# Fewer groups of value products, and causal masks written with the mask held instead of the selector

## What was changed

Three things. The value products of a step are in six groups and not eight: units 1 and 2 are one group, units 7 and 8 another, and in the order string a step has six p. Three groups, not four, are done a step later; of the places of the value products only that of unit 1 moves, from after eleven score units to after fourteen. The masks of the score units now hold the mask triangle as weights and stream 64 one-hot columns, twice; before they held the selector and streamed 64 and then 128 columns of the mask; they stand behind all parts of a unit. And one of the nine maxima banks of a head, that of the blocks (1, 0) and (5, 1), is masked on TensorE by two more matmuls of 128 columns, so that VectorE takes it in one plain reduction of 512 columns instead of two masked passes of 256.

```diff
-PV_GROUPS = ((0,), (1,), (2,), (3,), (4, 5), (6,), (7,), (8,))
+PV_GROUPS = ((0,), (1, 2), (3,), (4, 5), (6,), (7, 8))
...
-ORDER, PV_LATE = "xxpxxxpxxxppxxxppxxxpxxxpx", 4
+ORDER, PV_LATE = "xxpxxxpxxxpxxxpxxxpxxxpx", 3
...
+EQUAL_UNITS = ((1, 0), (5, 1))
+TENSOR_MASKED = (EQUAL_UNITS,)
...
-        pick = fixed("pick", [P, 2, P], BF16)
+        pick = fixed("pick", [P, 2, HALF_P], BF16)
...
+        later_keys = (hide[:, HALF_P:3 * HALF_P], hide[:, 0:2 * HALF_P])
+        sooner_queries = (hide[:, 3 * HALF_P:5 * HALF_P], hide[:, 2 * HALF_P:4 * HALF_P])
...
+                if units == EQUAL_UNITS and units in TENSOR_MASKED:
+                    places = row_max[t % 2][:].rearrange("p c h q -> p (c h q)")
+                    first, second = (c * 2 * QB + h * QB + qb for qb, c in units)
+                    nc.vector.tensor_reduce(places[:, first:second + 1:second - first],
+                                            src.rearrange("p (k n) -> p k n", k=2), AX.X, ALU.max)\
+                        .then_inc(max_taken, 1)
+                    return
...
+            def hide_keys(t, n, half):
+
+                h, units = 1 - n % 2, MAX_BESIDE[n // 2]
+                to = max_ps[((t - LEAD_STEPS) * UNITS + n) % MAX_BANKS]
+                rows, end = slice(h * HALF_P, (h + 1) * HALF_P), max_width(*units[0])
+                w, at = BLK - end, BLK - end - P + half * HALF_P
+                both = to.rearrange("p (a n) -> p a n", n=w)[:, end // w - 1:end // w + 1, at:at + HALF_P]
+                mm = nc.tensor.matmul(both, sooner_queries[half][rows, :], pick[rows, :, :],
+                                      start=False, stop=half == 1)
+                if half == 1:
+                    mm.then_inc(max_scores, 1)
...
-                    if cut:
-                        for half, (cols, of) in enumerate(((slice(0, HALF_P), slice(0, HALF_P)),
-                                                           (slice(0, P), slice(HALF_P, HALF_P + P)))):
-                            for h in heads:
-                                rows = slice(h * HALF_P, (h + 1) * HALF_P)
-                                mm = nc.tensor.matmul(to[h][:, cols], pick[rows, half, :], hide_q[rows, of],
-                                                      start=False, stop=half == 1)
-                                if last and half == 1:
-                                    mm.then_inc(st_scores, 1)
+                for half in range(2):
+                    for part in cuts:
+                        at = at_columns(unit, part) + half * HALF_P
+                        for h in heads:
+                            rows = slice(h * HALF_P, (h + 1) * HALF_P)
+                            mm = nc.tensor.matmul(scores_bank(t, 2 * own + h)[:, at:at + HALF_P],
+                                                  later_keys[half][rows, :], pick[rows, 0, :],
+                                                  start=False, stop=half == 1)
+                            if half == 1:
+                                mm.then_inc(st_scores, 1)
+                    if beside in TENSOR_MASKED:
+                        hide_keys(t + 2, 2 * own + heads[0], half)
```

More of the change, by code:

```diff
@@ L68 @@
 EVENTS = len(MAX_UNITS)
-MAX_BESIDE = (((3, 0),), ((1, 0), (5, 1)), ((4, 0),), ((5, 0),), ((0, 0), (6, 1)), ((7, 1),), ((2, 0), (4, 1)),
+MAX_BESIDE = (((3, 0),), ((1, 0), (5, 1)), ((4, 0),), ((5, 0),), ((6, 1), (0, 0)), ((7, 1),), ((2, 0), (4, 1)),
               ((7, 0),), ((6, 0),))
+EQUAL_UNITS = ((1, 0), (5, 1))
+TENSOR_MASKED = (EQUAL_UNITS,)
 TURN_AT = 4
 FIRST_TURN_AT = 3
-MASKS_MADE = 3 + 1 + 2 * 4
+MASKS_MADE = 3 + 1 + 2 * (2 + 3)
 MAX_BANKS = 4
@@ L104 @@
 assert sorted(unit for units in MAX_BESIDE for unit in units) == sorted(MAX_ORDER)
-PV_GROUPS = ((0,), (1,), (2,), (3,), (4, 5), (6,), (7,), (8,))
+PV_GROUPS = ((0,), (1, 2), (3,), (4, 5), (6,), (7, 8))
 PV_STEP = len(PV_GROUPS)
-NX_GROUPS = 4
+NX_GROUPS = 3
 COPY_AT = 8
-ORDER, PV_LATE = "xxpxxxpxxxppxxxppxxxpxxxpx", 4
+ORDER, PV_LATE = "xxpxxxpxxxpxxxpxxxpxxxpx", 3
+QUARTERS = ((0,), (1, 2), (3,))
 assert sorted(MAX_ORDER) == [(qb, c) for qb in range(QB) for c in range(qb // 4 + 1)]
-assert PV_LATE == KT and PV_GROUPS[:NX_GROUPS] == ((0,), (1,), (2,), (3,))
+assert len(QUARTERS) == PV_LATE and sum(PV_GROUPS[:NX_GROUPS], ()) == tuple(range(KT))
 assert ORDER.count("x") == UNITS and ORDER.count("p") == PV_STEP
@@ L210, in layer_kernel @@
         m_turn = [fixed(f"m_turn{r}", [P, 32]) for r in range(2)]
-        pick = fixed("pick", [P, 2, P], BF16)
+        pick = fixed("pick", [P, 2, HALF_P], BF16)
         later = fixed("later", [P, BLK], BF16)
-        hide_q = fixed("hide_q", [P, HALF_P + P], BF16)
+        hide = fixed("hide", [P, 5 * HALF_P], BF16)
+        later_keys = (hide[:, HALF_P:3 * HALF_P], hide[:, 0:2 * HALF_P])
+        sooner_queries = (hide[:, 3 * HALF_P:5 * HALF_P], hide[:, 2 * HALF_P:4 * HALF_P])
         SUMS = HEADS * SEQ // P
@@ L685, in _ @@
             make(nc.gpsimd.memset(later[:], 0.0))
-            make(nc.gpsimd.memset(hide_q[:], 0.0))
+            make(nc.gpsimd.memset(hide[:], 0.0))
             pool.wait_ge(small_made, 3)
@@ L699, in _ @@
                         out=pick[own, part, :], in_=pick[own, part, :], compare_op=ALU.not_equal, fill=1.0,
-                        base=part * HALF_P, pattern=[[-1, P]], channel_multiplier=1))
+                        base=0, pattern=[[-1, HALF_P]], channel_multiplier=1))
                 make(nc.gpsimd.affine_select(
-                    out=hide_q[own, 0:HALF_P], in_=hide_q[own, 0:HALF_P], compare_op=ALU.is_ge, fill=MASKED,
-                    base=0, pattern=[[1, HALF_P]], channel_multiplier=-1))
+                    out=hide[own, HALF_P:2 * HALF_P], in_=hide[own, HALF_P:2 * HALF_P], compare_op=ALU.is_ge,
+                    fill=MASKED, base=0, pattern=[[-1, HALF_P]], channel_multiplier=1))
+                make(nc.gpsimd.memset(hide[own, 2 * HALF_P:3 * HALF_P], MASKED))
                 make(nc.gpsimd.affine_select(
-                    out=hide_q[own, HALF_P:], in_=hide_q[own, HALF_P:], compare_op=ALU.is_ge, fill=MASKED,
-                    base=-HALF_P, pattern=[[1, P]], channel_multiplier=-1))
+                    out=hide[own, 3 * HALF_P:4 * HALF_P], in_=hide[own, 3 * HALF_P:4 * HALF_P], compare_op=ALU.is_ge,
+                    fill=MASKED, base=0, pattern=[[1, HALF_P]], channel_multiplier=-1))
             def values_of(t, j):
@@ L1085, in maxima @@
                 dve.wait_ge(max_scores, done + 1)
-                for k, (qb, c) in enumerate(MAX_BESIDE[n // 2]):
+                units = MAX_BESIDE[n // 2]
+                if units == EQUAL_UNITS and units in TENSOR_MASKED:
[5 more added lines that the diff above has]
+                    return
+                for k, (qb, c) in enumerate(units):
                     at, w = max_columns(n // 2, k), max_width(qb, c)
-                    ins = maximum_of(src[:, at:at + w], w, c == qb // 4, own[:, c, h, qb:qb + 1])
+                    ins = maximum_of(src[:, at:at + w], w, c == qb // 4 and units not in TENSOR_MASKED,
+                                     own[:, c, h, qb:qb + 1])
                 ins.then_inc(max_taken, 1)
@@ L1437, in max_scores_beside @@
                 (qb, c), at = MAX_BESIDE[n // 2][k], max_columns(n // 2, k)
-                w = max_width(qb, c)
+                w, masked = max_width(qb, c), MAX_BESIDE[n // 2] in TENSOR_MASKED
                 mm = nc.tensor.matmul(to[:, at:at + w], q_st[s][rows, qb * P:(qb + 1) * P],
-                                      k_st[s][rows, c * BLK:c * BLK + w], start=True, stop=True)
-                if at + w == BLK:
+                                      k_st[s][rows, c * BLK:c * BLK + w], start=k == 0 or not masked, stop=not masked)
+                if at + w == BLK and not masked:
+                    mm.then_inc(max_scores, 1)
[8 more added lines that the diff above has]
+                if half == 1:
                     mm.then_inc(max_scores, 1)
@@ L1446, in st_scores_of @@
                 s, unit = j % SLOTS, ST_UNITS[own]
+                cuts = [part for part, (kb, q0, _) in enumerate(unit) if kb == q0]
+                beside = MAX_BESIDE[own] if maxima else ()
                 for part, (kb, q0, blocks) in enumerate(unit):
-                    at, cut, last = at_columns(unit, part), kb == q0, part == len(unit) - 1
+                    at, last = at_columns(unit, part), part == len(unit) - 1
                     to = {h: scores_bank(t, 2 * own + h)[:, at:at + blocks * P] for h in heads}
@@ L1457, in st_scores_of @@
                         mm = nc.tensor.matmul(to[h], k_st[s][rows, kb * P:(kb + 1) * P],
-                                              q_st[s][rows, q0 * P:(q0 + blocks) * P], start=True, stop=not cut)
-                        if last and not cut:
+                                              q_st[s][rows, q0 * P:(q0 + blocks) * P],
+                                              start=part == 0, stop=last and not cuts)
```

(22 more changed lines are left out.)

## What the kernel has to compute

```python
scores = jnp.einsum('bqhd,bkhd->bhqk', xq, xk) * scale
causal = jnp.tril(jnp.ones((T, T), dtype=bool))
scores = jnp.where(causal[None, None], scores, NEG_INF)
probs = jax.nn.softmax(scores.astype(jnp.float32), axis=-1).astype(xq.dtype)
out = jnp.einsum('bhqk,bkhd->bqhd', probs, xv).reshape(B, T, C)
```

## Where the time went without the edit

| | before |
|---|---|
| median of 3 runs | 1072.02 us (1068.88 to 1072.4) |
| the profiled execution's own time | 1069.68 us |
| its span | 1067.6 us |
| PE busy / DVE busy / ACT busy, share of the span | 99% / 72% / 47% |
| chain that ended last, PE's share | 92% |
| of it: feed-forward products L1348 | 54% |
| values L1494 / scores L1457 / maxima scores L1439 / masks L1469 | 15% / 12% / 6% / 3% |
| stretch 220 to 300 us: PE / DVE / ACT busy | 80.00 / 79.58 / 65.86 of 80 us |

### Profiler output for the unedited kernel

One profiled execution on the slowest core, in us unless ns is written; L12 is line 12 of the kernel. 1 busy time (PEld: TensorE's weight loads), 2 busy tenths in 40 slices (PEclk: granted clock), 3 DMA queues, 4 the chain that ended last, 5 costly groups with the idle time before them and its releaser, 6 DMA issues.

```text
span 1067.6 us, 22660 instructions
## 1 busy us (share of the span) xinstructions
PE 1052.0 (99%) x8234; PEld 782.6 (73%) x8234; DVE 770.3 (72%) x1984; ACT 506.3 (47%) x920; POOL 132.2 (12%) x238
## 2 busy tenths in 40 slices
PE   9999999999999999999999999999999999999997
PEld 6787666666666666666658888878887888878886
DVE  6667789999999999999735556476554766555445
ACT  5231138888888888888664312323132231322221
POOL 2541330001000003013110010000100001000001
PEclk9999999999999999999999999999999999999999
DMA  6886565667644466555142000111001200001001
GB/s 241 263 277 182 151 208 132 151 165 182 143 83 82 91 153 156 95 122 122 22 159 80 20 1 1 60 63 37 1 7 54 88 11 0 1 1 40 0 0 40
DMA packets 60315, 98.25 MB, mean 92 GB/s; under 512 B 9536, under 2 KB 26432, under 8 KB 60224
## 3 DMA queue, kind: packets, MB, share of 16 engines
q1 hardware_dynamic: 60224, 97.02, 34.3%
HBM read 58.46 MB, written 38.01 MB: 90 GB/s over the span
## 4 chain that ended last, share of the span: by engine, by line
PE 92%; DVE 3%; DMA 2%; ACT 1%; issue 1%; POOL 1%; SPq 0%; POOLq 0%; DVEq 0%
PE psum L1348 54%; PE psum L1494 15%; PE psum L1457 12%; PE psum L1439 6%; PE psum L1469 3%; PE psum L1380 1%; DMA qk_parts<-rot_hi 1%; PE psum L1423 1%; PE psum L1601 1%; DMA k_st<-qk_parts 1%; DVE res L1252 1%; DMA x_raw<-xT 0%; ACT probs L900 0%; DVE psum L1063 0%; DVE x_lo L1015 0%
## 5 line engine op out<-in xcount | busy, mean ns | idle before, releaser
L900 ACT ACTIVATE probs<-psum 128x512 f32<-128x512 f32 x576 | 302.9, 598 | 68.0 <-PE psum L1469 32.7
L1063 DVE CUSTOM_DVE_ANT_0 psum<-psum,later 128x128 f32<-128x128 f32 (+3 forms) x512 | 234.1, 521 | 16.3 <-PE psum L1423 13.2
L1457 PE MATMUL psum<-q_st,k_st 50*128 50x512 f32 (+3 forms) x768 | 220.0, 388 | 2.0 <-ACT probs L900 1.1
L1439 PE MATMUL psum<-k_st,q_st 48*128 48x512 f32 (+1 forms) x720 | 201.1, 389 | 0.0
L1457 PEld LDWEIGHTS psum<-q_st,k_st 50*128 50x128 f32 x768 | 124.5, 186 | 76.3 <-ACT probs L900 71.5
L1494 PE MATMUL psum<-probs,v_pair 128*32 128x256 f32 (+1 forms) x2816 | 178.8, 348 | 0.4 <-DVE row_max L1065 0.4
L1065 DVE TENSOR_REDUCE row_max<-psum 128x1 f32<-128x512 f32 x240 | 147.4, 673 | 0.0
L1234 DVE TENSOR_TENSOR hid<-psum,hid 128x512 f32<-128x512 f32 x56 | 38.7, 690 | 149.9 <-PE psum L1348 149.8
L958 ACT ACTIVATE hid<-psum 128x512 f32<-128x512 f32 x56 | 33.5, 598 | 205.2 <-PE psum L1348 187.2
L1469 PE MATMUL psum<-hide_q,pick 64*128 64x64 bf16 (+1 forms) x1024 | 121.1, 210 | 0.0
L1439 PEld LDWEIGHTS psum<-k_st,q_st 48*128 48x128 f32 x720 | 110.3, 186 | 1.3 <-DVE row_max L1063 1.2
(11 more groups left out here) (134 smaller groups left out, 1636.5 us busy)
## 6 DMA issues: line engine op xcount, KB each, us to landing
qk_parts<-rot_hi SPq DMA_DIRECT2D x32, 512.0 KB, 5.2
q_st<-qk_parts SPq DMA_DIRECT2D x64, 192.0 KB, 5.2
k_st<-qk_parts SPq DMA_DIRECT2D x64, 192.0 KB, 5.7
qk_parts<-rot_lo SPq DMA_DIRECT2D x16, 512.0 KB, 5.8
attn_raw<-o_sb SPq DMA_DIRECT2D x64, 128.0 KB, 2.5
q_st<-m_turn SPq DMA_DIRECT2D x256, 2.0 KB
res<-x SPq DMA_DIRECT2D x4, 1024.0 KB, 6.1
recip<-sum_recip SPq DMA_DIRECT2D x16, 256.0 KB
```

Of the source, the lines that this page charges most:

```text
L900: nc.scalar.activation(probs[:, n, :], scores_bank(t, n) if isinstance(t, int) else st_ps[n % ST_RING], ACT.Exp, scale=SCALE)\
L1063: return nc.vector.tensor_tensor_reduce(src, src, later[:, BLK - w:], 1.0, 2 * MASKED, ALU.add, ALU.max, to)
L1439: mm = nc.tensor.matmul(to[:, at:at + w], q_st[s][rows, qb * P:(qb + 1) * P], k_st[s][rows, c * BLK:c * BLK + w], start=True, stop=True)
L1457: mm = nc.tensor.matmul(to[h], k_st[s][rows, kb * P:(kb + 1) * P], q_st[s][rows, q0 * P:(q0 + blocks) * P], start=True, stop=not cut)
```

## A guess before measuring

TensorE's own sequence was taken to bound the attention steps: 0.43 us saved by score masks less 0.21 us for maxima banks, net 0.21 us over 30 steps, some 6 us, giving 1066 us, range 1058 to 1076 us.

## Timing with the edit

Run time stayed within half a per cent, down by 0.44%.

The changed kernel takes 1066.01 us (median of 6 runs, 1063.65 to 1066.76) against 1071.01 us of the kernel before (6 runs): a ratio of 0.9956, interval 0.9942 to 0.9969, so 3.3 to 6.2 us are gained. The profiled executions have spans of 1063.6 and 1067.6 us. Each of the two holds one stretch of lowered TensorE clock, at different places (before: 544.7 to 548.1 us; after: within 35 to 42 us).

The account below looks back on a forecast made before the run.

Parts of the forecast that it names:

- TensorE sets the step and VectorE has nothing to spare: Attention steps of 12.17 us: TensorE's own sequence sets them; it waits for VectorE only 1.2 us of 280.
- 0.08 us for a pair of score masks: Score masks on TensorE: 0.42 ns a column, so 128-column pairs cost 0.053 us and 16 pairs save 0.43 us a step.
- A mask costs by the instruction, 0.04 us each, and not by its columns: Score masks: shorter ones save nothing, four new ones add 0.16 to 0.21 us a step; about 1078 us; slower by over 0.3%: 0.22.
- 0.21 us a step for masking the bank on TensorE: Two maxima banks a step, now masked on TensorE, add 256 columns each, 0.21 us a step.
- VectorE will follow: Maxima on VectorE: about 0.25 us less a masked bank, twice a step, more than TensorE gains, so no hold on TensorE.
- The 1.2 us of waits that the forecast set aside: Attention steps: TensorE waits for VectorE only 1.2 us of 280, taken as a sign that TensorE sets the step.
- 0.21 was forecast: Net gain on TensorE in each of 30 steps: 0.43 us saved by score masks less 0.21 us for maxima banks.
- The regrouping brings little: Value groups on TensorE: interruptions of the score units stay six; only unit 1 changes its place.

## Looking back

### Why the prediction was right in its sum and off in its terms

The forecast was 1066 us, and 1066.01 us were measured. The main cause of the gain is shown: the new score masks shorten TensorE's step. With the new groups of values alone the kernel took 1068.67 us, with the groups and the new score masks, but without the bank's move to TensorE, 1064.87 us (the kernel before: 1070.04 us beside both). In TensorE's own sequence the new masks are worth 0.266 us a step: 11.887 us with the maxima bank left unmasked, 12.153 us with the groups alone. The whole change needs both halves of the new mask code to pay for the bank's masks: with wide masks in the new place it took 1071.62 us, with narrow masks in the old place 1070.63 us, each about 0.1% slower than the kernel before.

**TensorE sets the step and VectorE has nothing to spare: right.** Leaving the 120 small matmuls that mask the bank off TensorE lowered the ratio to the kernel before from 0.9956 to 0.9911. Giving that bank of maxima back to VectorE filled it completely, and it then set the step, at 12.02 us.

**0.08 us for a pair of score masks, taken as a price by columns, hence 0.43 us a step saved by fewer columns: the step that failed.** The price came from two stretches (three score units each, between two groups of values; a step has six), one with a single pair and one with three. It holds as the price of a pair inside a stretch, but hardly by its columns: with pairs of 128 columns in place of 192 and the bank unmasked, the same two stretches took 0.967 and 1.111 us, still 0.07 us for a pair. Put back to their full width, the masks cost 0.167 us a step more and not 0.43, about 0.028 us for each of the six stretches, whether it has one pair or three. That is one pair of 64 fewer columns for each stretch, not for each of the sixteen pairs. The trace shows where they count: from the start of the second mask of a pair to the next scores it is 29 ns with 128 columns and with 64, but to a group of values behind it 147 and 120 ns. Why the columns are hidden inside a stretch is not shown. The Trainium skill ("TensorE: Matmul & The Clock Gate", Part 1, "Wait — 56ns, not 53.3ns?") puts warm back-to-back matmuls at their columns over 2.4 GHz plus a small constant, from which 64 fewer columns are, as an estimate, 27 ns less. At a granted clock of 1.00 the 27 ns ahead of the values agree; the 29 ns at both widths inside a stretch do not.

**A mask costs by the instruction, 0.04 us each, and not by its columns, the forecast's strongest case for a slower kernel: half right.** It describes the pairs inside a stretch, at 0.07 to 0.08 us for two masks. It misses the 0.167 us that the width saves ahead of the values, and the place of the masks.

**Not in the forecast: the place of the masks.** Behind all parts of a unit they save 0.167 us a step, since the second part no longer waits behind the mask. This made up for most of what the width lacked: together 0.266 instead of 0.43 us. Either alone gave about 0.10 us, so they are not independent.

**0.21 us a step for masking the bank on TensorE: right in size.** With these masks left out the step fell by 0.21 us. The size does not confirm a price by columns, as four masks at 0.04 to 0.05 us each come to 0.16 to 0.21 us too. In the trace the second mask of a pair starts 66 ns after a first one of 128 columns and 40 ns after one of 64, and the next scores 29 ns after the second at either width; so inside a stretch the columns of the first mask count and those of the second do not.

**VectorE will follow: right, but its relief was mis-sized twice.** The forecast was 0.25 us less for a masked bank, from the records of its passes; from start to start it is 0.17 us, as two masked passes take 0.38 us each and a plain reduction 0.60 us. And the sum gave the relief no time of its own. The 1.2 us of waits that the forecast set aside fall into four steps in which VectorE took a reciprocal of 0.54 us beside its maxima; those took 12.43 to 12.47 us and now take 12.10 to 12.14, worth 1.4 us. With the bank given back to VectorE they took 12.46 us again. In exchange the 26 other steps gain only 0.067 us each where 0.21 was forecast, 1.7 us in all. The steps together gain 3.1 us of the 6 forecast; the median came out 5.0 us lower (the interval of the ratio is 3.3 to 6.2 us), of which some 0.5 us may lie in the last two steps, and the rest isn't located. So the exact hit of the sum is partly luck. The bank's move to TensorE as such brings nothing: with the bank left to VectorE the kernel took 1064.87 us, a ratio of 0.9952 (0.9937 to 0.9967) to the kernel before, where the whole change has 0.9956 (0.9942 to 0.9969).

**The regrouping brings little: right in the step, open in the time.** Alone it was worth 0.013 us a step, some 0.4 us in all, but a ratio of 0.9985 (0.9975 to 0.9994), which is 0.6 to 2.7 us. The number of stretches stayed six, and so did the gap of 0.41 us in TensorE's weight loads behind a run of values that ends with 256 columns (0.20 us behind one that ends with 128). The Trainium skill ("TensorEngine Tiling (Array Packing)", "Key Properties") says that a change of the tiling mode drains the engine. These gaps, the same in all kernels here, agree.

### What to carry to other kernels

A price read from two places that differ in the number of instructions does not say that it goes by their columns: find a pair of places that differ in what the change will alter. Here columns saved counted only ahead of the values, at six places a step and not at sixteen. Small closing matmuls belonged behind all large ones of the same unit, or they held up the next part (0.167 us a step). And when an engine is full to 99%, look for the few steps in which it has extra work: here four of thirty steps gave 1.4 of the 3.1 us.

### What the hardware showed beyond that

The granted clock fell once, ahead of the last microseconds, in six of the seven profiled executions: between 36 and 42 us in five of them and at 545 us in before. Busy times of before around the fall (PE, PEld, DVE, ACT, POOL, then the granted clock, the DMA share and GB/s):

```profile
535.00:544.70 9.70, 8.70 (x88) 5.08 (x84) 4.53 (x10) 5.85 (x11) 3.75 (x7) 1.00 0.60 179
544.70:548.10 3.40, 3.40 (x30) 1.40 (x29) 1.41 (x4) 1.69 (x5) 0.00 (x0) 0.57 1.05 391
548.10:552.00 3.90, 3.90 (x65) 2.37 (x66) 0.00 (x0) 3.70 (x9) 0.00 (x0) 0.94 0.62 227
```

and of after:

```profile
30.00:35.00 5.00, 4.32 (x20) 3.23 (x18) 4.85 (x8) 0.00 (x0) 0.14 (x1) 1.00 0.87 270
35.00:42.00 7.00, 5.15 (x16) 4.11 (x17) 5.93 (x9) 3.61 (x5) 3.39 (x2) 0.76 0.48 142
```

A mean of 0.57 is nearly the whole stretch at 1.2 GHz of 2.4. In after the fall lies at a wait of 2.53 us for ScalarE, and the four other early falls lie at waits of 2.46 to 2.54 us at the same place. But before has a wait of 2.51 us there and kept its clock, and so did the kernel with the bank masked by VectorE, with a wait of 2.56 us and no fall at either place; what decides it is open. Single spans are therefore good to about 1.7 us here, and the steps of the trace, which repeat within 0.02 us, are the better measure.
